# One-hots of three edge layers made slot by slot with one-input operations, and layer 0's messages in five products per group

### What is the reference?

```python
edge_index = jnp.stack([src, dst])
x = _layernorm(x + _L0_gnn_ref(x, edge_index, ...))    # attention: h[src] * softmax weight, summed by dst
x = _layernorm(x + _L1_gnn_ref(x, edge_index, ...))    # graph convolution: h[row], summed by col
x = _layernorm(x + _L2_gnn_ref(x, ..., edge_type_50))  # relational: rows of dst, summed by src
x = _layernorm(x + _L3_gnn_ref(x, edge_index, edge_attr_32, ...))  # edge MLP with GELU, summed by dst
...
# layer 0
msg = h[src] * alpha[..., None]
out = jax.ops.segment_sum(msg, dst, num_segments=n).reshape(n, HC) + bias
# layer 1
agg = jax.ops.segment_sum(norm[:, None] * h[row], col, num_segments=N)
# layer 3
h = jax.nn.gelu(_layernorm(jnp.concatenate([x[row], edge_attr], -1) @ W1 + b1, g1, be1), approximate=False)
agg = jax.ops.segment_sum(h @ W2 + b2, col, num_segments=x.shape[0])
```

### What was edited?

The one-hots `OH01` (layers 0 and 1), `LOA0` (layer 0) and `OHX` (layer 3) are made one slot at a time: five compares of the iota with a per-partition scalar (`tensor_scalar`, one tensor input of 128 elements) stand where one compare of two broadcast tensors (`tensor_tensor`, 640 elements) stood. Layer 0's product of rows and softmax weights is cut from one operation over 640 elements into five over 128, still with two tensor inputs. `HIA0` stays. The semaphore is raised by the last of the five.

```diff
-                tt(OH01[:, h * HALF:(h + 1) * HALF, :], iotab[:, :].unsqueeze(1).broadcast_to(column),
-                   DLC[:, bass.ds(at, GROUP)].unsqueeze(2).broadcast_to(column), ALU.is_equal).then_inc(ev("l0_onehot"), 1)
-                tt(LOA0[:, h, :, :], iotab[:, :].unsqueeze(1).broadcast_to(column),
-                   LOC[:, bass.ds(at, GROUP)].unsqueeze(2).broadcast_to(column), ALU.is_equal)
+                for k in range(GROUP):
+                    last = ts1(OH01[:, h * HALF + k, :], iotab[:, :], DLC[:, bass.ds(at + k, 1)], ALU.is_equal)
+                last.then_inc(ev("l0_onehot"), 1)
+                for k in range(GROUP):
+                    ts1(LOA0[:, h, k, :], iotab[:, :], LOC[:, bass.ds(at + k, 1)], ALU.is_equal)
...
-                messages = GX[:, g * GROUP:(g + 1) * GROUP, :].rearrange("p k (h c) -> p k h c", h=HEADS)
-                tt(messages, messages,
-                   EXF[:, bass.ds(at, GROUP), 0:HEADS].unsqueeze(3).broadcast_to([P, GROUP, HEADS, HC]),
-                   ALU.mult).then_inc(ev("l0_messages"), 1)
+                for k in range(GROUP):
+                    message = GX[:, g * GROUP + k, :].rearrange("p (h c) -> p h c", h=HEADS)
+                    last = tt(message, message,
+                              EXF[:, bass.ds(at + k, 1), 0:HEADS].rearrange("p a h -> p (a h)").unsqueeze(2).broadcast_to([P, HEADS, HC]),
+                              ALU.mult)
+                last.then_inc(ev("l0_messages"), 1)
...
-                tt(OH01[:, h * HALF:(h + 1) * HALF, :], iotab[:, :].unsqueeze(1).broadcast_to([P, HALF, P]),
-                   DLC[:, bass.ds(i * RING + h * HALF, HALF)].unsqueeze(2).broadcast_to([P, HALF, P]),
-                   ALU.is_equal).then_inc(ev("l1_onehot"), 1)
+                for k in range(HALF):
+                    last = ts1(OH01[:, h * HALF + k, :], iotab[:, :], DLC[:, bass.ds(i * RING + h * HALF + k, 1)], ALU.is_equal)
+                last.then_inc(ev("l1_onehot"), 1)
...
-                tt(OHX[:, q // MS % 2, :, :], iotab[:, :].unsqueeze(1).broadcast_to([P, MS, P]),
-                   DLC[:, bass.ds(i * RING3 + q, MS)].unsqueeze(2).broadcast_to([P, MS, P]), ALU.is_equal).then_inc(ev("l3_onehot"), 1)
+                for k in range(MS):
+                    last = ts1(OHX[:, q // MS % 2, k, :], iotab[:, :], DLC[:, bass.ds(i * RING3 + q + k, 1)], ALU.is_equal)
+                last.then_inc(ev("l3_onehot"), 1)
```

### Where does the old version spend its time?

One profiled execution on the slowest core, in us unless ns is written; L12 is line 12 of the kernel. 1 busy time (PEld: TensorE's weight loads), 2 busy tenths in 40 slices (PEclk: granted clock), 3 DMA queues, 4 the chain that ended last, 5 costly groups with the idle time before them and its releaser, 6 DMA issues.

```text
span 5598.2 us, 118686 instructions
## 1 busy us (share of the span) xinstructions
PE 3981.9 (71%) x24117; PEld 2960.6 (53%) x24118; DVE 3607.6 (64%) x10778; ACT 2009.8 (36%) x6684; POOL 3990.7 (71%) x3352
## 2 busy tenths in 40 slices
PE   3666299984377777775777777777773788888884
PEld 3666288874255555553455555555552455555553
DVE  6888866655544444445655555555554788888886
ACT  1332122111111111111666665656662344444443
POOL 4666877774277777775588888888883577777771
PEclk6555555555555555555898888888886999999997
DMA  5776255652322222221244444444443445544451
GB/s 133 216 213 195 78 176 178 175 167 82 94 75 73 72 73 73 73 73 50 21 36 36 35 36 35 35 36 35 36 36 72 136 134 134 135 134 133 133 135 42
DMA packets 396080, 536.73 MB, mean 96 GB/s; under 512 B 86434, under 2 KB 273900, under 8 KB 396001
## 3 DMA queue, kind: packets, MB, share of 16 engines
q0 software_dynamic: 213152, 301.19, 28.4%
q1 hardware_dynamic: 134897, 125.62, 7.5%
q10 hardware_dynamic: 47952, 109.14, 6.5%
HBM read 408.63 MB, written 127.00 MB: 96 GB/s over the span
## 4 chain that ended last, share of the span: by engine, by line
POOL 36%; DMA 23%; issue 19%; DVE 10%; PE 8%; ACT 3%; SPq 1%; DVEq 1%; ACTq 0%; POOLq 0%
POOL ACCB L470 15%; POOL GR L462 14%; DMA acc_dram<-GR,ARENA 13%; POOL acc_dram L479 5%; DMA ARENA<-p_dram,SRCI 4%; POOL ARENA L496 2%; DMA g_dram<-GR 2%; PE WIDE L738 2%; DMA GR<-h_dram,SRCI 2%; DVE ARENA L1051 2%; PE WIDE L720 2%; DVE T L1051 2%; DVE ARENA L1592 1%; ACT GR L826 1%; DVE SS L1570 1%
## 5 line engine op out<-in xcount | busy, mean ns | idle before, releaser
L479 POOL DMA_INDIRECT acc_dram<-GR,ARENA x830 | 1283.3, 1546 | 349.2 <-ACT GR L826 222.1
L462 POOL DMA_INDIRECT GR<-h_dram,SRCI x830 | 949.0, 1143 | 331.9 <-issue 240.4
L496 POOL DMA_INDIRECT ARENA<-p_dram,SRCI x830 | 864.8, 1042 | 302.8 <-issue 158.4
L470 POOL DMA_INDIRECT ACCB<-h_dram,SRCI x830 | 864.2, 1041 | 274.9 <-issue 252.1
L667 PE MATMUL WIDE<-ACCB 128*128 128x128 f32 x1660 | 635.2, 492 | 332.8 <-DMA ACCB<-h_dram,SRCI 283.1
L826 ACT ACTIVATE ACCB<-WIDE (+2 forms) x1667 | 642.5, 385 | 385.5 <-PE WIDE L797 329.7
L738 PE MATMUL WIDE<-ACCB 128*128 128x128 f32 x3320 | 596.5, 309 | 234.8 <-issue 234.8
L738 PEld LDWEIGHTS WIDE<-ACCB 128*128 128x128 f32 x3320 | 541.5, 220 | 391.3 <-issue 283.4
L784 PE MATMUL WIDE<-W1es,GR 128*128 128x320 f32 x1660 | 633.2, 464 | 147.0 <-DVE ARENA L1051 116.6
L1501 DVE SCALAR_TENSOR_TENSOR ACCB<-WIDE,ARENA,ACCB 128x128 f32<-128x128 f32 x1660 | 567.5, 350 | 192.4 <-ACT ACCB L959 162.6
L629 PE MATMUL WIDE<-ACCB 128*128 128x128 f32 x1660 | 567.8, 492 | 140.1 <-DVE ACCB L1051 102.2
(11 more groups left out here) (324 smaller groups left out, 6563.5 us busy)
## 6 DMA issues: line engine op xcount, KB each, us to landing
T<-pairs_dram ACTq DMA_DIRECT2D x167, 320.0 KB
g_dram<-GR SPq DMA_DIRECT2D x166, 320.0 KB
ACCB<-g_dram ACTq DMA_DIRECT2D x166, 320.0 KB
ARENA<-src_rows_dram SPq DMA_DIRECT2D x166, 160.0 KB, 3.1
GR<-h_dram,SRCI POOLq DMA_INDIRECT x830
ACCB<-h_dram,SRCI POOLq DMA_INDIRECT x830, 3.0
acc_dram<-GR,ARENA POOLq DMA_INDIRECT x830
GR<-in_attr SPq DMA_DIRECT2D x830, 16.0 KB
```

What stands on the lines that cost most here:

```text
L462: pool.indirect_dma_start(GR[:, q, :], None, h_dram[:, :], row_of(j)).then_inc(landed[q], 16)
L470: pool.indirect_dma_start(GX[:, q, :], None, h_dram[:, :], row_of(j)).then_inc(l1_landed[q], 16)
L479: pool.indirect_dma_start(acc_dram[q % NACC][:, :], bass.IndirectOffsetOnAxis(ap=SCI[:, j:j + 1], axis=0), GR[:, q, :], None, compute_op=A ...
L496: pool.indirect_dma_start(HC3[:, j % RING3, :], None, p_dram[:, :], bass.IndirectOffsetOnAxis(ap=SRCI[:, j:j + 1], axis=0)).then_inc(lande ...
```

### What were the times without the change?

| | |
|---|---|
| time, median of 3 runs (lowest to highest) | 5595.82 us (5591.43 to 5612.83) |
| span of the profiled execution | 5598.2 us |
| TensorE matmul busy | 3981.9 us (71%) |
| VectorE (DVE) busy | 3607.6 us (64%), 10778 instructions |
| ScalarE (ACT) busy | 2009.8 us (36%) |
| GpSimd (POOL) busy | 3990.7 us (71%), 3352 instructions |
| granted TensorE clock, mean of the span | 0.721 |
| chain of work that ended last | POOL 36%, DMA 23%, issue 19%, DVE 10%, PE 8% |

### What happened to the run time?

Change in run time: -1.7%.

The kernel took 5502.72 us (median of 4 runs, 5501.81 to 5520.19) against 5603.15 us of the kernel before beside it: a ratio of 0.9829, 95% interval 0.9807 to 0.985, about 100 us less.

The account below looks back on a forecast made before the run. GpSimd's gathers were taken to bound layers 1 and 3, a nearly full TensorE layer 0. From 5596 us, minus 71 (layer 1), 30 (layer 3) and 15 (layer 0), gave about 5480 us, range 5430 to 5575.

Parts of the forecast that it names:

- Layer 1, 71 us, from one delay of 0.43 us per group of five gathers: Layer 1: one-input one-hots remove a 0.43 us gather delay in each of 166 groups, about 71 us off.
- Layer 3, 30 us, with VectorE taking over as the limit: Layer 3: VectorE rises from 1.16 to about 1.28 us per slot and becomes the limit; about 30 us saved, not 80.
- Layer 0, VectorE's added time hidden: Layer 0: two one-hots and five products add about 1.1 us, making 3.6 of TensorE's 3.74 us per group, hidden.
- Layer 0, quicker gathers, 15 us sooner: Layer 0: quicker gathers end the stage perhaps 15 us sooner.
- The strongest way to slower, 350 ns per compare without overlap: Layer 0 VectorE needs 4.8 us per group, adding some 160 us; layer 3 gains nothing; near 5685 us; slower overall 0.11.

### Why was the prediction right in the sum and wrong in layer 0?

The forecast was 5480 us, 116 us less than before; the kernel took 5503, about 100 less than the kernel before beside it. The sum came this near partly by luck, since layer 3 gave 9 us more than forecast and hides some of the 24 us by which layer 0 was missed. The main cause of the gain is the one forecast: GpSimd's gathers set the pace of layers 1 and 3, and a VectorE compare of 640 elements with two tensor inputs had held a gather up until it ended. With short one-input compares the mean gather fell from 1.041 to 0.956 us in layer 1 and from 1.042 to 0.994 in layer 3, and these layers became 70 and 39 us shorter.

- *Layer 1, 71 us, from one delay of 0.43 us per group of five gathers.* Measured 70, by the mechanism named. The second input, though, is not what matters most there: with compares just as short but of two tensors, layer 1 was still 61 us shorter than before.
- *Layer 3, 30 us, with VectorE taking over as the limit.* Measured 39, and the reason for the cut was wrong. VectorE's time per slot came to 931.16/778 = 1.20 us, not 1.28, since a one-input compare in a train adds 0.20 to 0.23 us and not 0.27. The slot takes 1.298 us, and that is still the gather: 0.994 us busy and 0.305 idle before the next. Here the single input does matter: with compares just as short but of two tensors layer 3 gained nothing (1291 us, 1289 before), and 35 of 592 gathers took over 1.3 us against 2 of 616 with one input.
- *Layer 0, VectorE's added time hidden.* It was hidden, with some luck in the sum. The 1.1 us put down for two one-hots and five products is what two one-hots alone come to at the forecast's price (twice 1.4 less 0.83), with nothing for the products, which grew from 0.82 to 1.09 us. But the price of a compare was too high as well: VectorE took 450.18 us for 143 groups, 3.15 us per group where it had 3.6, and TensorE was as busy from 680 to 1200 us as before (483 us against 484).
- *Layer 0, quicker gathers, 15 us sooner.* This is the step that failed. That the gathers end the layer was right: the sums had used up their lead over the gathers by about 1220 us, and TensorE was busy for only 54% of the time from 1220 to 1330 us. But the gathers became slower (1.157 us in the mean, 1.143 before) and the layer 9 us longer. The forecast took it that fewer long two-input operations mean quicker gathers, and did not ask what gathers meet instead: the products, still of two inputs, now five in a row without a gap (a train) of 1.09 us. Of 65 gathers that began before the last product of a train did, 60 were held to the end of that train.

What the runs put in its place: layer 0's two halves of the change work against each other. With the five products alone, layer 0 was 43 us shorter than before. With the five products and both its one-hots left whole, and layers 1 and 3 changed, the kernel took 5451.1 us (ratio 0.9727), and layer 0 was 58 us shorter than under the whole change, with 294 gathers in 400 us where the whole change has 257. Making either of the two one-hots slot by slot, the first or the second, lost all of that (5499.7 and 5509.2 us). So the slot-by-slot one-hots in layer 0 cost some 50 to 58 us, and this is shown.

By what they cost it is shown up to the gathers. With both one-hots whole, none of the 65 gathers that began before the last product of a train was held to the end of that train, where the whole change held 60 of 65. The traces show a difference that goes with this, the moment of the gather's beginning: with both whole, 64 of the 65 began 0.26 to 0.29 us into the train, behind a gather that had waited for the end of the long first one-hot, and all 64 ended some 0.82 us after the end of the second product, so they got in between the products. With the whole change none began in that stretch. With only the second one-hot slot by slot 70 gathers began 0.18 to 0.20 us into the train, and 66 of them were held to its end. That the moment is the cause was not tested by moving it alone, and why a tenth of a microsecond decides is open. Whether GpSimd asks again at intervals that fall in or out of step with operations of 0.20 us was not tried.

The strongest way to slower, 350 ns per compare without overlap, did not come: neighbours written as f32 overlap by about 0.08 us, as the forecast had it, and a train of five takes 1.06 to 1.27 us.

The Trainium skill, "SBUF — State Buffer", section "Who interferes with whom", says that a VectorE instruction with two SBUF inputs contends with a GpSimd instruction that reads SBUF. The trace agrees for a single operation: in the kernel before, a gather, which reads its row numbers from the SBUF tile `SRCI`, ended 0.82 us after the 0.83 us compare beside it. Of VectorE's two-port modes, in which it also takes the pair of ports that it shares with GpSimd, the same section of the Trainium skill says that whoever issues first has the shared pair of ports for the whole instruction. Here the hold was not always for one instruction: with the first one-hot slot by slot, gathers of 1.83 and 2.79 us lasted until 0.82 us after the end of five and of seven two-input instructions.

### What carries over to other kernels?

Where GpSimd's indirect DMAs set the pace, look at which VectorE operations their longest records overlap: here a long two-input operation held them to its end (1.37 us where 0.94 is undisturbed), and cutting it, or giving it a scalar as its second input, can be worth more than the VectorE time it adds. Apply such a change stage by stage and time each: here it gave 70 and 39 us in two layers and made a third 9 us longer, which with its one-hots left whole became 50 us shorter than before. In that layer other two-input operations remained, so look also at when the gathers begin beside those: a long operation that holds a gather also sets when the next one begins. A chain whose pieces recur in both traces gives the stages' own times without further runs.

### What did the runs show of the hardware?

- A short operation does not always let a waiting gather in. Trains of 128-element two-input operations, each 0.28 us long and starting 0.20 us apart, let gathers in at the end of the second one in one kernel (1.04 us per gather) and held them to the last in another (up to 1.9 us for those that began within the train); with one of layer 0's one-hots split, both occurred in one kernel, and the longest gather there took 2.99 us. Of the gathers that began 0.26 to 0.29 us into such a train, 133 of 133 in three kernels were let in; of those that began 0.18 to 0.20 us in, 79 of 84 in two kernels were held to its end.
- One-input compares beside gathers lengthen too. Of the 3325 compares with `DLC` in the kernel after, all four layers together, 2595 took under 0.3 us and 249 over 0.4, up to 0.59. Of these 249, 184 began 0.45 to 0.65 us after a gather or scatter of GpSimd did, and only 263 of the other 3076. The train in layer 1 that has a gather beginning within it takes 1.24 us, where the shortest take 1.07. "SBUF — State Buffer" of the Trainium skill, section "Who interferes with whom", lists `tensor_scalar` among the operations that can enter a two-port mode and then contend, where their operands meet its conditions. No run here shows which mode these compares ran in; the gathers beside them in layer 1 took 0.94 to 1.07 us, so they were held little.
- A compare of 128 bf16 elements with a scalar, written as f32, adds no more VectorE time in a train (0.20 us in the median) than a two-input one of the same size (five in 1.09 us, 0.20 us apart).
